# Moving the high-half scaling of x from ScalarE to GpSimd, and issuing the x transpose ahead of the sigmoid

## The diff under test

`upper_x` moves from ScalarE's program to GpSimd's, where it stands behind the gather of each step and ahead of the adding scatter. It is now a `tensor_scalar` of GpSimd. On ScalarE the issue of the transpose (`turn_x`) moves from behind `sigmoid` to ahead of it. `lower_x` on VectorE still waits for `x16_high`.

```diff
 # GpSimd
+            def upper_x(T, k):
+
+                pool.wait_ge(gathered[k], slot_count(T, k))
+                if not direct(T - 2):
+                    pool.wait_ge(turned[(k - 2) % UNROLL], turn_count(T - 2, (k - 2) % UNROLL))
+                pool.sem_inc(S["turn"], 1)
+                pool.tensor_scalar(x16[:, k % 2, 0:H], xg[:, k, :], X_UNIT, None, ALU.mult).then_inc(S["x16_high"], 1)
             def step(T, k):
                 gather(T + 4, k)
+                upper_x(T + 3, (k + 3) % UNROLL)
                 if not known(T):
                     add(T - 1, (k - 1) % UNROLL)
...
             for T in range(1, FROZEN):
                 gather(T + 4, T)
+                if not direct(T + 3):
+                    upper_x(T + 3, (T + 3) % UNROLL)
                 add(T - 1, T - 1)
 # ScalarE
-            def upper_x(T, k):
-
-                act.wait_ge(gathered[k], slot_count(T, k))
-                if not direct(T - 2):
-                    act.wait_ge(turned[(k - 2) % UNROLL], turn_count(T - 2, (k - 2) % UNROLL))
-                nc.scalar.mul(x16[:, k % 2, 0:H], xg[:, k, :], X_UNIT).then_inc(S["x16_high"], 1)
-
...
                 high_x(T + 1, (k + 1) % UNROLL)
-                if not direct(T + 3):
-                    upper_x(T + 3, (k + 3) % UNROLL)
                 if not known(T, FROZEN):
                     split_high(own, "early")
-                sigmoid(T, k)
                 if not direct(T + 3):
                     turn_x(T + 3, (k + 3) % UNROLL)
+                sigmoid(T, k)
                 if not known(T):
                     scale_y(T - 1, (k - 1) % UNROLL)
```

## The computation

```python
def _L0_ffn_ref(hidden_states, router_weight, router_bias, gate_up_proj, gate_up_proj_bias, down_proj, down_proj_bias):
    # hidden_states: layernorm(x); E, D, H = 16, 512, 512; TOP_K = 4; ALPHA = 1.702; LIMIT = 7.0
    logits = x @ router_weight.T + router_bias
    top_val, top_idx = jax.lax.top_k(logits, TOP_K)
    top_val = jax.nn.softmax(top_val, axis=-1)
    router_scores = jnp.zeros_like(logits).at[jnp.arange(T)[:, None], top_idx].set(top_val)
    gate_up = jnp.einsum('th,ehd->etd', x, gate_up_proj) + gate_up_proj_bias[:, None, :]
    gate = jnp.minimum(gate_up[..., ::2], LIMIT)
    up = jnp.clip(gate_up[..., 1::2], -LIMIT, LIMIT)
    glu = gate * jax.nn.sigmoid(gate * ALPHA)
    out = jnp.einsum('etd,edh->eth', (up + 1.0) * glu, down_proj) + down_proj_bias[:, None, :]
    out = (out * router_scores.T[:, :, None]).sum(axis=0)
```

## Baseline

| | before |
|---|---|
| median of 3 runs | 920.75 us |
| profiled execution | 923.27 us, span 921.3 us |
| TensorE busy | 760.4 us (83%) |
| VectorE busy | 620.8 us (67%) |
| ScalarE busy | 438.7 us (48%) |
| GpSimd busy | 314.3 us (34%) |
| TensorE busy from 300 to 800 us | 98.9, 97.0, 97.2, 94.3, 97.4 us of each 100 |
| granted TensorE clock from 300 to 800 us | 0.98 to 1.00 |

### One profiled run, no edit

The page is one execution under the profiler, slowest core; times in us unless marked ns, Lnnn a source line. Parts: engine busy times, 40 slices in busy tenths (PEclk is TensorE's granted clock), DMA queues, the critical chain, the costliest instruction groups (busy, mean ns, idle before and its releaser), DMA issues.

```text
span 921.3 us, 16694 instructions
## 1 busy us (share of the span) xinstructions
PE 760.4 (83%) x3294; PEld 598.9 (65%) x3295; DVE 620.8 (67%) x1138; ACT 438.7 (48%) x733; POOL 314.3 (34%) x353
## 2 busy tenths in 40 slices
PE   4464826166689999999999999999999999989892
PEld 1134425155468788778787787877787877768671
DVE  4678758397375856786767857777776677676451
ACT  3998668622153534454453534543553355352231
POOL 1231636475422332323332323242233223232231
PEclk9665655557799999999999999999999999999996
DMA  8401111117477775886949688699859575944452
GB/s 285 183 0 47 46 46 47 47 47 219 102 162 172 151 179 89 212 208 137 248 85 251 153 184 213 150 203 241 199 123 241 93 197 121 242 79 77 77 91 31
DMA packets 145007, 130.77 MB, mean 142 GB/s; under 512 B 104118, under 2 KB 106422, under 8 KB 144886
## 3 DMA queue, kind: packets, MB, share of 16 engines
q1 hardware_dynamic: 32742, 74.22, 23.6%
q0 software_dynamic: 18496, 36.79, 20.2%
q10 hardware_dynamic: 93648, 18.51, 15.8%
HBM read 84.31 MB, written 28.90 MB: 123 GB/s over the span
## 4 chain that ended last, share of the span: by engine, by line
PE 16%; ACTq 15%; issue 15%; DVE 15%; ACT 5%; DMA 4%; DVEq 3%; POOL 1%; POOLq 0%
PE gate_up_ps L908 9%; PE bank L908 6%; DVE gu L1113 6%; ACTq L668 5%; ACTq L264 4%; ACTq L636 4%; DMA out_dram<-yb,aslot 3%; ACT w L707 3%; DVE gc L1117 2%; DVE w L1144 2%; DVE x L1102 1%; ACTq L702 1%; DVE hl L1107 1%; POOL slot_rows L411 1%; ACT hh L675 1%
## 5 line engine op out<-in xcount | busy, mean ns | idle before, releaser
L908 PE MATMUL gate_up_ps<-w,xh 128*128 (+1 forms) x1152 | 364.7, 398 | 0.3 <-DVE xl L1092 0.3
L458 POOL DMA_INDIRECT out_dram<-yb,aslot x72 | 130.2, 1808 | 435.8 <-ACT yb L688 410.8
L908 PEld LDWEIGHTS gate_up_ps<-w,xh 128*128 128x128 f32 x1152 | 212.5, 190 | 42.5 <-issue 0.9
L908 PE MATMUL gate_up_ps<-w,xl 128*128 (+1 forms) x576 | 226.0, 392 | 0.0
L908 PE MATMUL bank<-w,hh 128*128 (+1 forms) x576 | 191.8, 415 | 37.5 <-DVE hl L1107 36.2
L1107 DVE TENSOR_TENSOR hl<-bank,hh 128x512 fp32r<-128x512 f32 x72 | 49.7, 690 | 167.8 <-ACT hh L675 138.3
L908 PEld LDWEIGHTS bank<-w,hh 128*128 128x128 f32 x576 | 109.9, 197 | 78.0 <-issue 45.2
L675 ACT CAST hh<-bank 128x512 fp32r<-128x512 f32 x72 | 42.3, 588 | 181.5 <-issue 83.6
L908 PEld LDWEIGHTS gate_up_ps<-w,xl 128*128 128x128 f32 x576 | 108.7, 189 | 23.9
L908 PE MATMUL bank<-w,hl 128*128 (+1 forms) x288 | 116.8, 406 | 0.0
L1144 DVE TENSOR_TENSOR w<-raw_w,w 128x1536 f32 x56 | 96.0, 1755 | 29.9 <-issue 19.7
(11 more groups left out here) (213 smaller groups left out, 805.9 us busy)
## 6 DMA issues: line engine op xcount, KB each, us to landing
raw_w<-_L_ffn_gate_up_proj_dram SPq DMA_DIRECT2D x64, 512.0 KB
raw_w<-in_L_ffn_down_proj_dram SPq DMA_DIRECT2D x64, 256.0 KB
bgu<-n_gate_up_proj_bias_dram SPq DMA_DIRECT2D x16, 512.0 KB
x_sb<-in_x_dram SPq DMA_DIRECT2D x4, 1024.0 KB, 10.9
xn_rows<-xn SPq DMA_DIRECT2D x4, 1024.0 KB
out_dram<-x_sb SPq DMA_DIRECT2D x4, 1024.0 KB
xg<-xn_rows,gslot POOLq DMA_INDIRECT x76, 4.3
out_dram<-yb,aslot POOLq DMA_INDIRECT x72
```

The source lines that it names most:

```text
L458: pool.indirect_dma_start(out_v, bass.IndirectOffsetOnAxis(aslot[:, k, 0:1], 0), yb[:, k % 2, :], None, bounds_check=TOKENS - 1, oob_is_er ...
L908: last = nc.tensor.matmul(out_ps, lhs[:, rows], w[:, bass.ds(buf, 1), part, c, cols].rearrange("p a d -> p (a d)"), start=(m == 0), stop=( ...
```

## Measured

Change in run time: +3.2%.

| | before | after |
|---|---|---|
| median | 923.24 us (9 runs) | 951.28 us (9 runs) |
| ratio | | 1.0325, 95% interval 1.0302 to 1.0348 |
| profiled span | 921.3 us | 955.2 us |
| TensorE busy | 760.4 us | 765.7 us |
| VectorE busy | 620.8 us | 623.8 us |

The kernel was forecast to gain some 8 us and lost 28. None of the engines got much more work but GpSimd, and that one is still idle for more than half of the span. Waits and order have to explain the loss.

What follows compares the result with a forecast made beforehand. The prediction took TensorE to bound the tiles. 17 waits, each shortened by 0.5 to 0.9 us, give 8 to 15 us; less a few microseconds in weight-split tiles, net about 8 us: 913 us, range 903 to 924.

Steps and rivals of the forecast that it cites:

- TensorE bounds the tiles: Tiles: TensorE is busy for 94 to 99 of every 100 us, so a gain over some 20 us is out of reach.
- only its waits for hl can be won: TensorE ahead of the down product: its loss inside tiles is mostly the wait for hl, 23.9 us in 17 waits.
- the transpose's issue fits ahead of the sigmoid: ScalarE: 1.31 us of issue fits into 2.35 us idle; yb starts up to 0.9 us earlier, winning 8 to 15 us.
- the high half is there 0.1 to 0.9 us late: VectorE's low half waits for GpSimd's high half, there at 612.2 to 612.8, wanted at 612.07; gate work slips 0.1 to 0.9 us.
- the slip hides: Gate work: most of its slip hides, as h is ready over a microsecond before TensorE turns it.
- an earlier scatter brings the gather forward: GpSimd: yb up to 0.9 us earlier lets the scatter start earlier, which brings the gather forward; no separate gain given.
- The way to a slower kernel: Weight-split tiles: VectorE full, GpSimd's high half 1 us late in many, through hl to TensorE; about 932 us; slower 0.20.

## Looking back

### Why the prediction was wrong

The kernel was forecast at 913 us and took 951.28. The main cause: GpSimd's scaling pass, 1.68 us on average where ScalarE took 0.62, stands behind the gather and the scatter in GpSimd's program, and VectorE waits for it ahead of the gate work. That closes a loop over all tiles: scatter, gather, pass, low half, gate, sigmoid, yb, scatter. Even an undisturbed turn takes 8.99 us, where TensorE needs 8.65 for a tile when nothing holds it up, and the tiles came every 9.78 us on average. Two runs show it. The same pass at the same place with nobody waiting for it took 905.20 us, beside 903.73 without a pass (both with the issue moved; 0.980 of the kernel before). With the wait kept and the pass cut to 0.85 us by a plain copy (scale left out), the kernel took 915.42 us.

- **That TensorE bounds the tiles and that only its waits for hl can be won: right only in part before, and wrong after.** TensorE had just 16% of the chain that ended last before, and 51% once the issue was moved alone: a loop through ScalarE's tail and VectorE's gate, with the issue in it, had held many tiles to about 8.9 us in place of TensorE's 8.65. After the full change GpSimd's loop sets the pace. GpSimd's share of the chain rose from 1% to 23%, and TensorE's wait for hl, forecast to shrink, grew from 27.3 to 49.1 us from 250 us on.
- **That the transpose's issue fits ahead of the sigmoid: right, and undersized.** Forecast as 8 to 15 us, it gave 19.5 us alone (903.73 us; 18.2 against the kernel before measured beside it, ratio 0.9795). Little of that came through the waits that were counted, which went from 27.3 to 21.2 us. The ScalarE and VectorE loop got shorter, and the granted clock stayed at 1.00 where a longer wait had been followed by three to four microseconds at 0.50.
- **That the high half is there 0.1 to 0.9 us late: the step that failed, by its size.** The forecast rested on a one-input copy of 0.61 us and a two-input operation of 1.26 us on GpSimd. The multiplication is neither: its shortest took 1.49 us, its median 1.53, the mean 1.68. VectorE waited 96.0 us in 68 tiles, 1.4 us each. The Trainium skill, GPSIMD Engine Reference, section "Engine selection", advises VectorE for elementwise work and calls a one-input operation on GpSimd "roughly line-rate". The traces come near that for the copy (0.62 us at the shortest) and not for the multiplication (1.49 us): VectorE's one-input `tensor_scalar` of 128x512, a minimum in fp32, took 0.43.
- **That the slip hides, and an earlier scatter brings the gather forward: failed too.** The slack of over a microsecond ahead of TensorE's transposes of h was real for one tile (in the kernel before, hb was ready at 607.19 us and turned at 608.78). But the scatter waits for yb, and yb stands behind the late sigmoid, so that the slip came round to the next gather and pass. A slip inside a loop isn't paid from slack once; it sets the period. The forecast followed the path forward to TensorE and not back to GpSimd. With the issue also put into the loop, behind the sigmoid, the kernel took 1020.68 us; with the gather taken out of the loop, 936.03.
- **The way to a slower kernel** was named as a high half 1 us late in tiles with a weight split, for 932 us. The late half was right, but it was in 68 tiles and not in the split ones alone. The splits do make turns longer: the pass took 2.12 us beside VectorE's split and the hl behind it, 1.50 in a quiet tile.

By the medians, moving the issue gained 19.5 us (923.24 - 903.73), and moving the scaling on top of that lost 47.5 (951.28 - 903.73), which gives the 28.0 that the kernel lost. The copy parts the 47.5: 35.9 us (951.28 - 915.42) go with the 0.83 us by which the multiplication is longer than the copy, and 11.7 us (915.42 - 903.73) remain with the copy in the loop.

What stays open is the exact share of the clock in these differences. What it lacked of 1.00, summed from 250 to 850 us, was 8.5 us in the kernel before, 12.0 after, 1.7 with the issue moved alone and 0.6 with the copy. By that estimate 7 of the 19.5 us and 10 of the 47.5 went through the clock, in each case behind longer waits of TensorE, but no run held the clock fixed.

### What to carry to other kernels

When work moves to an engine that looks idle, follow its program order back as well as forward: what must that engine finish before it gets there, and does this wait for the very work that will now wait for the moved piece? If so, add up the turn of that loop and compare it with the period of the engine that sets the pace, taken from a tile in which nothing holds that engine up (8.65 us here, where a tile of the kernel before showed 8.95). A price for the moved operation must come from the same operation on that engine, since a copy at 0.6 us and a multiplication at 1.5 us on the same tile size decided between a gain of 0.8% and a loss of 3.3%. And test the halves of a change apart: here one gained 19.5 us, and the pair lost 28.

### What the runs showed of the hardware

GpSimd's `tensor_scalar` multiplication of 128x512 from fp32 to fp16 took 1.49 us at the shortest, its copy of the same shapes and types 0.62. Both are stretched by VectorE's neighbouring work, to 2.15 and 1.29 us. In turn, VectorE's low half went from a mean of 688 to 890 ns when GpSimd's pass ran beside it. The Trainium skill, GPSIMD Engine Reference, section "Specifications", says that GpSimd shares its SBUF interfaces with VectorE, with contention beside instructions of two SBUF inputs; the traces agree, as the low half has two such inputs and the split too. With the pass ahead of the gather, passes wholly beside VectorE's split took 1.49 to 2.85 us, and the pair of split instructions 3.84 to 3.93 us in place of 3.43. A pass beside hl and xl alone, with one SBUF input each, took 1.49.

TensorE's granted clock fell to 0.50 for three to four microseconds behind five waits of 2.05 to 2.82 us in the kernel before, and a pair of matmuls then took 1.05 us in place of 0.62. Behind one wait of 2.13 us it stayed at 1.00, and so it did behind the waits of 1.23 to 1.31 us with the issue moved.

GpSimd took 1.1 to 1.4 us for a gather's issue, by the means of the runs. Where the pass needed the rows of the gather right ahead of it, it waited 4.7 us on average, and 7.7 at most, for them to land.
